# A graph layer with mixture-of-experts: a ring of 32 gathers, windows of 48 nodes, edge groups in one block, and SyncE's tile load ahead of the combining stores

### Which function is being tuned?

```python
def gnn(x, edge_src, edge_dst, edge_weight, weight, bias):
    support = x @ weight
    msgs = support[edge_src] * edge_weight[:, None]
    return segment_sum(msgs, edge_dst, num_segments=N_NODES) + bias

def ffn(xf, Wg, bg, W1, b1, W2, b2):
    top_w, top_i = top_k(xf @ Wg + bg, 2)
    top_w = softmax(top_w)
    w_dense = sum(one_hot(top_i, 8) * top_w[..., None], axis=1)
    out = 0
    for e in range(8):
        h = gelu(xf @ W1[e] + b1[e])
        out = out + w_dense[:, e:e + 1] * (h @ W2[e] + b2[e])
    return out

x = x + gnn(layernorm(x), src, dst, edge_weight, gnn_weight, gnn_bias)
x = x + ffn(layernorm(x), Wg, bg, W1, b1, W2, b2)
```

### What does the change do?

The ring has 8 groups (32 gathers), and the window of a group has 48 nodes. TensorE waits once for all four gathers of a group, on one semaphore for each group of the ring. In the first sweep an expert's edge groups come in one block after the chunk's linear map or turning and ahead of the expert's first tile, where they stood one by one between the quarters of that tile; the waits for the chunk's sums and logits move behind the first tile's first product, and the gate's result moves from ps_h to ps_o. A chunk has four half-bank places in PSUM, given on and read in pairs, where it had two whole banks. The sends of the second set's first chunk come one pair of groups later. SyncE may reload the tile buffer in the first sweep as soon as the tile is transposed, and in the second sweep it starts the tile load (turn) ahead of the stores of the combined blocks.

```diff
@@ -110,7 +110,7 @@
-    GT, WIN, NR = 4, 64, 4
+    GT, WIN, NR = 4, 48, 8
     GE = GT * 128
@@ -119,6 +119,8 @@
     NWIN = -(-N // WIN)
+    ACC_PARTS = 6
+    NA = N + WIN + -(N + WIN) % (ACC_PARTS // KD)
@@ -151,7 +153,7 @@
     SEND_AT = [COMPLETE[c.index] + pairs_beside(c) + 2 for c in CHUNKS[:L0 - 2]] + [U0, U0 + 2]
-    SEND_AT += [min(HEAD_U[e + 1] + 2, NP) for e in TURN_AT]
+    SEND_AT += [min(HEAD_U[e + 1] + 3, NP) for e in TURN_AT]
     assert sorted(SEND_AT) == SEND_AT
@@ -197,7 +199,6 @@
     EDGE_ROWS = ((0, 96), (96, NG - 1))
-    ACC_PARTS = 6
@@ -240,7 +241,7 @@
         before_i = sb("before_i", [1, 1], i32)
-        acc = sb("acc", [128, KD, N + WIN])
+        acc = sb("acc", [128, KD, NA])
         idx_ring = sb("idx_ring", [128, RING], i32)
@@ -307,8 +308,9 @@
         ps_b1 = ps_m[:, 256:256 + X * KH]
-        places = (ps_m, ps_y)
-        ps_gate = ps_h[0:P, 0, :]
+        places = (ps_m[:, 0:256], ps_m[:, 256:512], ps_y[:, 0:256], ps_y[:, 256:512])
+        ps_gate = ps_o[0:P, 0, :]
+        assert D == 256 and CM <= len(places)
         ps_rank = ps_m[0:P, 0:CM * X]
@@ -327,7 +329,7 @@
         s_whole = [sem(f"s_whole{r}") for r in range(CRING)]
-        pre, main = EdgeSems(sem, "pre", NR), EdgeSems(sem, "main", RING)
+        pre, main = EdgeSems(sem, "pre", NR), EdgeSems(sem, "main", NR)
         ch = ChunkSems(sem, CHUNKS)
@@ -368,6 +370,10 @@
             return lambda: group(*next(left))
+
+        def both(c, b):
+
+            return min(c.a + (b - c.a | 1) + 1, c.z)
@@ -448,7 +454,7 @@
                     if k == 0:
-                        sp.wait_ge(q.y_split, g + 2)
+                        sp.wait_ge(q.tile_t, g + 2)
                     else:
@@ -464,7 +470,7 @@
                 if k == 0:
-                    sp.wait_ge(q.y_split, 1)
+                    sp.wait_ge(q.tile_t, 1)
                 else:
@@ -485,14 +491,15 @@
                                 sp.dma_start(G[a:z, 3 * r + 2, :], of_chunk(out, c)[a:z, place, :]).then_inc(s_base[r], 16)
+                    turn(first)
+                    if k == 0 and i == X - 1:
+                        first_tile(SETS[1])
+                    if k == 1:
                         for b in COMBINE_AT[i - 1] if i else ():
...
                                 sp.dma_start(of_chunk(out, c)[a:z, place, :], G[a:z, 3 * r + 2, :]).then_inc(s_whole[r], 16)
-                    turn(first)
-                    if k == 0 and i == X - 1:
-                        first_tile(SETS[1])
                     with sp.Fori(first + 1, end) as g:
@@ -541,8 +548,8 @@
                 own(pool.memset(scx[k][:, 0:SHX], 0.0))
-            flat_acc, width = flat(acc[:, :, :]), KD * (N + WIN) // ACC_PARTS
-            assert width * ACC_PARTS == KD * (N + WIN)
+            flat_acc, width = flat(acc[:, :, :]), KD * NA // ACC_PARTS
+            assert width * ACC_PARTS == KD * NA
             for i in range(ACC_PARTS):
@@ -569,7 +576,7 @@
                         pool.indirect_dma_start(G[:, k, :], None, xn_d,
-                                                bass.IndirectOffsetOnAxis(src_t[:, n, c:c + 1], 0)).then_inc(main.gathered[k], 16)
+                                                bass.IndirectOffsetOnAxis(src_t[:, n, c:c + 1], 0)).then_inc(main.gathered[n % NR], 16)
@@ -686,11 +693,11 @@
                 for b in range(c.a, c.z):
-                    act.wait_ge(ch.yt, b + 1)
+                    act.wait_ge(ch.yt, both(c, b))
                     if b >= 2:
...
                     nc.scalar.activation(yt_sb[:, b % 2, :, :],
-                                         places[b % 2][:, 0:KD * 128].rearrange("q (k p) -> q k p", p=128)[:, :, 0:P],
+                                         places[b - c.a].rearrange("q (k p) -> q k p", p=128)[:, :, 0:P],
                                          ACT.Copy).then_inc(ch.yt_sb, 1)
@@ -804,9 +811,9 @@
                 pe.wait_ge(main.window, n + 1)
+                pe.wait_ge(main.gathered[n % NR], (n // NR + 1) * 16 * GT)
                 for c in range(GT):
                     k = n % NR * GT + c
-                    pe.wait_ge(main.gathered[k], (n // NR + 1) * 16)
                     for m in range(KD):
@@ -818,24 +825,29 @@
-            def take_place(b, read):
-                if free[b % 2]:
-                    done_by, n = free[b % 2]
-                    pe.wait_ge(done_by, n + 1)
-                free[b % 2] = (read, b)
+            def take_place(c, b, read):
+
+                k = b - c.a
+                if k % 2 == 0 and free[k // 2]:
+                    done_by, n = free[k // 2]
+                    pe.wait_ge(done_by, n)
+                free[k // 2] = (read, both(c, b))
+                return places[k]
...
                 v = acc[:, :, c.first:c.first + c.nodes].rearrange("q k (p b) -> q k b p", b=c.blocks)
-                take_place(b, ch.sum)
+                place = take_place(c, b, ch.sum)
                 for m in range(KD):
-                    last = nc.tensor.matmul(places[b % 2][0:P, 0:D], v[:, m, b - c.a, :], wn_sb[:, m, :],
+                    last = nc.tensor.matmul(place[0:P, 0:D], v[:, m, b - c.a, :], wn_sb[:, m, :],
                                             start=(m == 0), stop=(m == KD - 1))
...
                 pe.wait_ge(ch.yt_sb, b + 1)
+                if c.index and b == c.a:
+                    pe.wait_ge(ch.logits, c.index)
                 for m in range(KD):
@@ -843,9 +855,9 @@
                 pe.wait_ge(ch.y, b + 1)
-                take_place(b, ch.yt_sb)
+                place = take_place(c, b, ch.yt_sb)
                 for m in range(KD):
-                    last = nc.tensor.transpose(places[b % 2][:, m * 128:m * 128 + P],
+                    last = nc.tensor.transpose(place[:, m * 128:m * 128 + P],
                                                yr[:, c.index % 2, b - c.a, m * 128:(m + 1) * 128], ident[0:P, 0:P])
@@ -856,7 +868,7 @@
                 nc.tensor.matmul(ps_tot[:, 0:c.blocks * X], ones[0:P, :], mk, start=True, stop=True).then_inc(ch.rank, 1)
-                free[0] = (ch.pos, c.index)
+                free[0] = (ch.pos, c.index + 1)
@@ -907,7 +919,7 @@
-                    def tile(g, beside=lambda: None):
+                    def tile(g, summed=None, turned=None):
                         pe.wait_ge(q.y_split, g + 1)
@@ -920,9 +932,12 @@
                             last.then_inc(q.hidden, 1)
-                            beside()
+                        if summed:
+                            pe.wait_ge(ch.sum, summed.z)
                         transpose_tile(g + 1)
                         pe.wait_ge(q.biased, g + 1)
+                        if turned:
+                            pe.wait_ge(ch.logits, turned.index + 1)
                         pe.wait_ge(s_split2, STEPS * (load + 1))
@@ -932,19 +947,11 @@
                                                                 stop=(c == KH - 1 and n == 2))
-                            if j == NQ - 1:
-                                last.then_inc(q.result, 1)
-                            beside()
+                        last.then_inc(q.result, 1)
...
                     if k == 0:
-                        left = iter(range(2 * HEAD_U[i], 2 * HEAD_U[i + 1]))
-
-                        def beside():
-                            n = next(left, None)
-                            if n is not None:
-                                group(n // 2, n % 2)
-
+                        left = range(2 * HEAD_U[i], 2 * HEAD_U[i + 1])
                         if i in LINEAR_AT or i in TURN_AT:
@@ -952,13 +959,13 @@
                             c = TURN_AT[i]
+                            pe.wait_ge(q.biased, first + 1)
                             for b in range(c.a, c.z):
...
                             gate(c, c.z - 1)
-                            pe.wait_ge(ch.logits, c.index + 1)
-                        if i in LINEAR_AT:
-                            pe.wait_ge(ch.sum, LINEAR_AT[i].z)
-                        tile(first, beside)
+                        for n in left:
+                            group(n // 2, n % 2)
+                        tile(first, LINEAR_AT.get(i), TURN_AT.get(i))
                         if i in TURN_AT:
@@ -1144,9 +1151,9 @@
                 for b in range(c.a, c.z):
-                    dve.wait_ge(ch.lin, b + 1)
+                    dve.wait_ge(ch.lin, both(c, b))
                     place = xr[:, c.index % 2, b - c.a, :]
-                    V.tensor_tensor(place, places[b % 2][0:P, 0:D], place, ALU.add).then_inc(ch.sum, 1)
+                    V.tensor_tensor(place, places[b - c.a][0:P, :], place, ALU.add).then_inc(ch.sum, 1)
                     dve.wait_ge(ch.sum, b + 1)
@@ -1346,33 +1353,24 @@
                     if k == 0:
-                        left = iter(range(2 * HEAD_U[i], 2 * HEAD_U[i + 1]))
-
-                        def beside():
-                            n = next(left, None)
-                            if n is not None:
```

(12 more changed lines are left out.)

### What does the profiler show before the change?

One profiled execution on the slowest core, in us unless ns is written; L12 is line 12 of the kernel. 1 busy time (PEld: TensorE's weight loads), 2 busy tenths in 40 slices (PEclk: granted clock), 3 DMA queues, 4 the chain that ended last, 5 costly groups with the idle time before them and its releaser, 6 DMA issues.

```text
span 1023.2 us, 16439 instructions
## 1 busy us (share of the span) xinstructions
PE 799.1 (78%) x5365; PEld 774.3 (76%) x5365; DVE 442.8 (43%) x1229; ACT 309.6 (30%) x594; POOL 589.5 (58%) x570
## 2 busy tenths in 40 slices
PE   1186689759766743999999979999969779777984
PEld 0186679658765743999989979999869779777984
DVE  6332233314323350445646543546534554456532
ACT  5110101000000001252433432447435355356532
POOL 4477777777777774777777777330153243245312
PEclk9999995556556555999999987999979889889988
DMA  7998796733653942464564636242245445454422
GB/s 200 271 327 285 247 317 203 217 99 112 189 156 111 269 127 72 122 201 156 171 204 126 224 107 195 84 134 67 66 113 140 125 102 130 144 123 108 126 46 47
DMA packets 104891, 160.20 MB, mean 157 GB/s; under 512 B 18146, under 2 KB 82131, under 8 KB 104680
## 3 DMA queue, kind: packets, MB, share of 16 engines
q0 software_dynamic: 34688, 69.13, 25.2%
q1 hardware_dynamic: 53988, 64.24, 20.5%
q10 hardware_dynamic: 16132, 25.81, 7.8%
HBM read 107.42 MB, written 51.61 MB: 155 GB/s over the span
## 4 chain that ended last, share of the span: by engine, by line
PE 51%; DMA 15%; POOL 14%; DVE 8%; issue 7%; SPq 1%; ACT 1%; DVEq 1%; ACTq 1%; POOLq 0%
PE ps_o L932 18%; PE ps_h L919 14%; PE ps_agg L779 14%; DMA G<-xn_d,src_t 11%; POOL G L571 10%; POOL y_d L584 4%; DMA yg<-y_d 2%; PE ps_y L892 2%; DVE w_lo L1129 2%; PE ps_h L840 1%; DVE G L1399 1%; DMA xe_int<-in_src 1%; PE ps_m L833 1%; PE ps_y L833 1%; DMA y_d<-yr,pos_i 1%
## 5 line engine op out<-in xcount | busy, mean ns | idle before, releaser
L571 POOL DMA_INDIRECT G<-xn_d,src_t x416 | 421.1, 1012 | 164.2 <-issue 116.3
L779 PE MATMUL ps_agg<-S,G 128*128 128x64 f32 x1664 | 306.4, 357 | 92.5 <-DMA G<-xn_d,src_t 91.0
L779 PEld LDWEIGHTS ps_agg<-S,G 128*128 128x128 f32 x1664 | 293.8, 269 | 106.3 <-DMA G<-xn_d,src_t 65.0
L721 ACT ACTIVATE hf<-ps_h,b_t 128x256 f32<-128x256 f32 x272 | 113.6, 468 | 270.4 <-PE ps_h L919 245.1
L919 PE MATMUL ps_h<-y_hi,w_hi 128*128 128x256 f32 x544 | 160.5, 295 | 6.2 <-DVE y_lo L1310 3.3
L919 PE MATMUL ps_h<-y_hi,w_lo 128*128 128x256 f32 x544 | 157.0, 289 | 0.0
L919 PE MATMUL ps_h<-y_lo,w_hi 128*128 128x256 f32 x544 | 156.1, 287 | 0.0
L1316 DVE TENSOR_TENSOR h_lo<-hf,h_hi 128x512 fp32r<-128x512 f32 x136 | 93.3, 692 | 140.0 <-ACT h_hi L724 139.2
L1097 DVE TENSOR_TENSOR S<-iota_w,rel_t 128x256 f32<-128x256 f32 x104 | 44.1, 426 | 246.2 <-PE ps_agg L779 241.5
L615 POOL DMA_INDIRECT result<-ost,add_i x34 | 58.2, 1711 | 155.1 <-DVE ost L1333 148.0
L932 PE MATMUL ps_o<-w_hi,h_hi 128*128 128x256 f32 x544 | 119.8, 304 | 5.7 <-DVE h_lo L1316 5.7
(11 more groups left out here) (163 smaller groups left out, 642.4 us busy)
## 6 DMA issues: line engine op xcount, KB each, us to landing
w_raw<-in_L_ffn_W ACTq DMA_DIRECT2D x24, 1024.0 KB, 5.5
y_d<-fill SPq DMA_DIRECT2D x14, 896.0 KB, 5.9
y_d<-fill SPq DMA_DIRECT2D x14, 777.0 KB, 8.2
G<-xn_d,src_t POOLq DMA_INDIRECT x416, 3.3
yg<-y_d SPq DMA_DIRECT2D x19, 259.0 KB, 2.8
yg<-y_d SPq DMA_DIRECT2D x19, 256.0 KB, 3.4
y_d<-ost SPq DMA_DIRECT2D x17, 256.0 KB
w_raw<-in_L_ffn_W SPq DMA_DIRECT2D x4, 1024.0 KB, 12.8
```

The source lines that it names most:

```text
L571: pool.indirect_dma_start(G[:, k, :], None, xn_d, bass.IndirectOffsetOnAxis(src_t[:, n, c:c + 1], 0)).then_inc(main.gathered[k], 16)
L721: nc.scalar.activation(hf[:, j % 2, m, :], ps_h[:, j % 2, m * T:(m + 1) * T], ACT.Gelu, bias=b1_t[:, e * KH + c:e * KH + c + 1]).then_inc( ...
L779: return nc.tensor.matmul(ps_agg[:, k // GT % 2, m * WIN:(m + 1) * WIN], G[:, k, m * 128:(m + 1) * 128], S[:, k, :], start=start, stop=stop)
```

### What were the times without the change?

| what | before |
|---|---|
| median of 3 runs (lowest, highest) | 1024.45 us (1024.07, 1026.89) |
| the profiled execution: time, span | 1024.94 us, 1023.2 us |
| TensorE matmul busy | 799.1 us (78%) |
| GpSimd busy | 589.5 us (58%) |
| VectorE busy | 442.8 us (43%) |
| ScalarE busy | 309.6 us (30%) |
| granted TensorE clock, mean | 0.835 of full |
| clock at 90-330, 460-540, 660-735, 800-900 us | 0.66, 0.96, 0.98, 0.90 |
| the chain that ended last | PE 51%, DMA 15%, POOL 14%, DVE 8%, issue 7% |

### Faster or slower?

Run time went up by 0.76%.

The changed kernel takes 1032.57 us (median of 10 runs, 1030.02 to 1034.04), the kernel before 1024.34 us (10 runs). The ratio is 1.0076 with a 95% interval of 1.0061 to 1.0090: slower by 0.8%, where 966 us had been forecast.

What follows compares the result with a forecast made beforehand. The prediction took the time as three stages with different limits: first 400 us, first sweep, second sweep. 1024.5 less 42 (second sweep) and 15 (first sweep) is about 967 us; it expected 966, range 946 to 984.

Steps and rivals of the forecast that it cites:

- Second sweep: Second sweep: tile load moved ahead of VectorE's adds saves 42 us, leaving about 1 us of backlog at each place.
- The reading: Second sweep's chain: TensorE waits for loads SyncE starts behind VectorE's adds; seven places, 2.5 to 8.5 us each, about 49.
- the place that was read: Second sweep, an expert's second tile: nothing to transpose until 806.9 us, next product 7.85 us where 5.77 is usual.
- First sweep: First sweep: fewer waits for gathers and other results, less new waits in blocks, net 15 us saved.
- a wait for gathers of 2 to 4 us in three blocks: First sweep: blocks of experts 0, 1 and 4 need gathers sooner, each waiting 2 to 4 us.
- the larger ring: First sweep: 32 gathers in flight instead of 16 win some 15 us, and 4 at a wait near 467 us.
- the moved waits: First sweep: waits on sums, logits and row placement, now behind edge groups, give back about 4 us.
- 48 columns don't help TensorE, the weight load sets the pace: First 400 us: four weight loads take 0.92 us, four for an 8-column product 0.96, so 48 columns win nothing.
- First 400 us: Before the first sweep: GpSimd's issue, 1.26 us a gather, sets the pace and stays; nothing is won.
- The forecast of slower by starving blocks: Blocks starve at lower clock, 20 us extra; row sends or VectorE's backlog take second sweep's gain: about 1030 us, chance 0.02.

### Why was the prediction wrong?

Main cause: the edge products, put in one run ahead of the expert's tile, lose TensorE's full clock or find it low, and don't get it back. An edge group is 16 small matmuls of 48 columns, and a block is up to eight groups in a row. The six blocks took 140.0 us, where the same 46 groups at full clock, 1.73 us each, take 79.6 us: 60.4 us lost. With the groups back between the quarters of the tile and all else of the change kept, the kernel takes 975.1 us instead of 1032.6; the other parts of the change win about 50 us.

1. Second sweep, forecast 42 us saved: right. It went from 252.6 to 208.7 us. With only SyncE's order changed in the old kernel the time is 979.9 us (ratio 0.956, 0.954 to 0.959) and the second sweep 209.4 us. The reading held in its parts: TensorE had waited for a tile load that SyncE issued behind VectorE's combining adds. With the load ahead of the stores VectorE's backlog is next: TensorE's wait at the place that was read falls from 5.8 to 0.6 us, and the product behind it takes 5.99 us at a granted clock of 1.00 instead of 7.85 at 0.70.

2. First sweep, forecast 15 us saved: this step failed, as the first sweep became 50.8 us longer. The prediction counted for the block only a wait for gathers of 2 to 4 us in three blocks, and left the groups' own time as it was, 1.73 us where they stood between wide products. No block waited for a gather. But it is the place that gave the 1.73 us. The block at 455.7 us begins at a granted clock of 1.00, falls to 0.50 after 6 us, and takes 21.57 us with TensorE busy throughout; blocks of 128 products that begin low take 27.4 or 27.5 us, twice the 13.8. The tile's first product then starts at the low clock and takes 6.9 to 8.2 us instead of 5.66, some 12 us more over the six experts. The kernel before had a sign of it: in its first 400 us, where no expert's tile is worked, a group in the chain often took 3.3 to 3.65 us. The other terms of that step, the larger ring and the moved waits, were put at 23 us in sum and gave less: with the groups between the quarters, and so without the blocks' cost, the first sweep is 316.5 us, 15.8 shorter than before. That this equals the forecast net of 15 is chance. One of the waits stayed: at expert 3 of the changed kernel the chain still runs through VectorE's weight splits, choice and row placement from 598.9 to 611.3 us, in which TensorE is idle for 2.6 us.

3. "48 columns don't help TensorE, the weight load sets the pace": right at full clock (1.72 us a group with 48 columns, 1.73 with 64) and at the lower one (3.28 and 3.31 us), but only half of it. Window width matters in a run: with 64 columns a block behind full-speed products takes 14.24 us, with 48 21.3 to 21.7. The changed kernel with 64 took 1001.1 us in a single run, 31 us less. So the loss has two halves. The window of 48 lets a full clock fall within a block, and a block of either width leaves a low clock low. The second half was tested by itself: the block of 64 behind the tile's first product, which brings the clock back first, took 14.2 us also at the experts where it had taken 27.5, and the kernel 974.1 us.

4. First 400 us, "GpSimd's issue sets the pace, nothing is won": right that nothing was won. The first sweep begins at 402.3 us, before at 401.6.

5. The forecast of slower by starving blocks named the wrong cause. It came out at 1030 us by blocks that wait for gathers at the lower clock, and by row sends or VectorE's backlog that would take the second sweep's gain. The low clock came, but without a wait for gathers, and the second sweep's gain was had; that 1030 lies near the measured 1032.6 is chance.

The Trainium skill, "TensorE: Matmul & The Clock Gate", Part 1, says that "the default state is throttled, and activity releases the throttle", and describes the clock as set by how busy TensorE has been. In this trace busy time was not enough: from 461.7 to 477.3 us the matmul row is busy 15.60 of 15.60 us, and the clock is 0.50. The measurement decides; what of these products the chip counts is not shown here. On TensorE the two windows differ only in the streamed part, 64 or 48 columns, with the same weight load of 128 columns; why that decides between holding and falling stays open. So does why one block of 64 columns, behind the turning and gate of a chunk, fell from 1.00 to 0.50 some 0.8 us after its start.

### What carries over to other kernels?

The time of a small product is that of its neighbourhood: before moving short matmuls out from between wide ones, look at their pace and the granted clock in stretches where they already run with few wide ones about, and price them at that pace until a run shows better. If short products must stand in a row, put them directly behind wide ones and don't narrow them for the engine's sake when the pace doesn't gain by it: blocks of 64 columns kept the full clock there, blocks of 48 lost it. And time parts alone: starting one tile load ahead of the stores gave 4.4% here, which the rest of the same change hid completely.

### What did the hardware show that was not expected?

- A gap-free run of float32 products of 128x128 by 48 columns fell from the granted clock 1.00 to 0.50 about 6 us after its start, with TensorE busy 100%, in all three blocks that began at full pace. The same run with 64 columns held 1.00 for its 14.2 us in all three blocks behind wide products, in four of 128 and one of 96 products behind a tile's first product as well, and fell within 1 us in one that stood behind the small products of a turning and gate.
- A run of either width that begins at 0.50 stayed there for 27.4 us without a gap, while the wide products behind a block of 48 columns, 48 matmuls of 256 columns, brought the clock back within those 48 (7.98 us instead of 5.66).
- Between wide products, 16 of the same narrow ones at a time run at full clock (1.72 us), and there a clock of 0.50 came back within 10 us at the start of the first sweep.
